# An eight-core macaron block: the fetch of the second key pack issued after key product 5 instead of after the fifth pair of value rows

### What is the reference?

```python
x = L0_attn_x                                   # (2, 1024, 256)
x = x + 0.5 * ffn(layernorm(x))
x = x + attn(layernorm(x))
x = x + 0.5 * ffn(layernorm(x))

def attn(x):
    # lora_linear: x @ W.T + b + 0.5 * (x @ Bm.T) @ Am.T
    q, k, v = (split(lora_linear(x, ...)) for each of q, k, v)   # 16 heads of 16 features
    scores = einsum('bhqd,bhkd->bhqk', q, k) * 16 ** -0.5
    out = einsum('bhqk,bhkd->bhqd', softmax(scores), v)
    return lora_linear(merge(out), Wo, bo, Bo, Ao)
```

### Which lines change?

One condition in ScalarE's walk through the front. The fetch was issued after the step ("rows", 4), the fifth of the twelve; it is now issued after ("key", 5), the tenth. The order on the other engines, the fetch itself and what it waits for are as before.

```diff
             else:
                 beside(kind, i, bank)
-            if (kind, i) == ("rows", 4):
+            if (kind, i) == ("key", 5):
                 proj.load_pack(act, dram, 1, k_packs[1])
             for f, piece in WIDEN_BEHIND.get((kind, i), ()):
                 proj.widen_on_scalar(act, wide[f], f, piece)
```

### Where does the old version spend its time?

The page is one execution under the profiler, slowest core; times in us unless marked ns, Lnnn a source line. Parts: engine busy times, 40 slices in busy tenths (PEclk is TensorE's granted clock), DMA queues, the critical chain, the costliest instruction groups (busy, mean ns, idle before and its releaser), DMA issues.

```text
span 433.1 us, 7096 instructions; the slowest of 8 cores (422.1 to 433.1 us)
## 1 busy us (share of the span) xinstructions
PE 402.0 (93%) x2538; PEld 308.3 (71%) x2538; DVE 310.0 (72%) x649; ACT 205.0 (47%) x423; POOL 108.7 (25%) x136
## 2 busy tenths in 40 slices
PE   4895999999999999999999778899999999999796
PEld 4884887888888778888888655566656555556696
DVE  2599778868597967979647558777677877633675
ACT  1472344432344233443336323677777888743332
POOL 0654351041003133031000040023215467221220
PEclk9997999999999999999999995999999999969999
DMA  7910124001000100001341198220750320000000
GB/s 215 307 37 24 50 83 161 2 0 50 0 1 2 48 2 24 1 2 54 141 154 42 65 237 279 75 74 8 220 192 2 99 73 28 2 0 2 0 2 24
DMA packets 17458, 30.14 MB, mean 70 GB/s; under 512 B 1872, under 2 KB 9360, under 8 KB 17424
## 3 DMA queue, kind: packets, MB, share of 16 engines
q1 hardware_dynamic: 14560, 20.79, 15.0%
q10 hardware_dynamic: 2672, 8.39, 5.9%
q0 software_dynamic: 192, 0.52, 0.5%
HBM read 18.91 MB, written 10.75 MB: 68 GB/s over the span
## 4 chain that ended last, share of the span: by engine, by line
PE 79%; DVE 8%; DMA 5%; issue 3%; ACT 3%; SPq 1%; POOL 0%; ACTq 0%; DVEq 0%
PE front_ps L1659 7%; PE front_ps L1644 6%; PE ffn_gate_ps L48 6%; PE ffn_gate_ps L49 5%; PE ffn_gate_ps L50 5%; PE ffn_out_ps L703 5%; PE ffn_out_ps L705 5%; PE ffn_out_ps L704 5%; PE ffn_up_ps L50 4%; PE ffn_up_ps L48 4%; PE ffn_up_ps L49 4%; PE max_ps L1621 4%; PE front_ps L1574 2%; DMA k_stack<-x_sb 2%; DMA ffn_hidden<-in_keys 2%
## 5 line engine op out<-in xcount | busy, mean ns | idle before, releaser
L1792 DVE TENSOR_REDUCE maxima<-max_ps 128x2 f32<-128x1024 f32 x64 | 77.6, 1221 | 16.0 <-PE max_ps L1621 15.9
L810 ACT ACTIVATE ffn_tanh<-ffn_gate_ps 128x512 f32<-128x512 f32 x48 | 28.8, 599 | 108.0 <-PE ffn_gate_ps L50 108.0
L1722 ACT ACTIVATE probs<-front_ps 128x512 f32<-128x512 f32 x128 | 69.1, 594 | 10.8 <-PE front_ps L1644 9.7
L1045 DVE SCALAR_TENSOR_TENSOR ffn_gated<-ffn_tanh,ffn_gate_ps 128x512 f32<-128x512 f32 x48 | 32.9, 685 | 38.1 <-ACT ffn_tanh L810 38.1
L1659 PE MATMUL front_ps<-probs,values 128*32 128x256 f32 x512 | 41.4, 395 | 0.7 <-ACT probs L1722 0.4
L703 PE MATMUL ffn_out_ps<-ffn_hidden_hi,block 128*128 128x512 f32 x96 | 40.5, 422 | 0.0
L704 PE MATMUL ffn_out_ps<-ffn_hidden_hi,block 128*128 128x512 f32 x96 | 38.3, 399 | 0.0
L705 PE MATMUL ffn_out_ps<-ffn_hidden_lo,block 128*128 128x512 f32 x96 | 38.3, 399 | 0.0
L888 POOL TENSOR_TENSOR ffn_mix<-ffn_row_exp,ffn_expo 128x512 f32<-128x512 f32 x16 | 16.4, 1043 | 80.7 <-DVE ffn_row_exp L1012 80.7
L1036 DVE TENSOR_TENSOR ffn_hidden_lo<-ffn_hidden,ffn_hidden_hi 128x512 fp32r<-128x512 f32 x48 | 36.3, 756 | 0.1
L1527 POOL TENSOR_TENSOR inverse_sum<-turned,minus_one 128x4 f32<-128x4 f32 x15 | 15.3, 1017 | 75.7 <-ACT turned L1583 75.7
(11 more groups left out here) (301 smaller groups left out, 993.8 us busy)
## 6 DMA issues: line engine op xcount, KB each, us to landing
k_stack<-x_sb SPq DMA_DIRECT2D x12, 256.0 KB, 2.4
k_stack<-wide_blocks SPq DMA_DIRECT2D x12, 256.0 KB, 2.8
x_sb<-in_x SPq DMA_DIRECT2D x4, 512.0 KB, 8.8
k_stack<-v_rows SPq DMA_DIRECT2D x4, 512.0 KB, 5.0
x<-x_sb SPq DMA_DIRECT2D x4, 512.0 KB, 2.9
wide_blocks<-k_stack SPq DMA_DIRECT2D x1, 2048.0 KB, 9.1
k_pack<-k_stack ACTq DMA_DIRECT2D x1, 2048.0 KB, 10.0
ffn_xhi<-k_stack ACTq DMA_DIRECT2D x1, 2048.0 KB, 9.9
```

What stands on the lines that cost most here:

```text
L1045: v.scalar_tensor_tensor(out=gated[:, :], in0=tanh[:, u % 2, :], scalar=1.0, in1=gate_ps[:, u % 2, :], op0=ALU.add, op1=ALU.mult).then_inc ...
L1722: act.activation(probs[:, pair % PROBS, j, :], score_ps[:, n % RING, :], ACT.Exp, scale=SCORE_SCALE).then_inc(ring_out, 1)
L1792: v.reduce_max(maxima[:, g % 2, m // 2, m % 2, :], max_ps[:, m % 2, :, :], axis=AXIS_X).then_inc(pair_max, 1)
```

### How long did it take before?

| what | value |
|---|---|
| median of 3 runs | 431.93 us (431.58 to 432.51) |
| profiled execution, its time | 434.87 us |
| profiled execution, span of the slowest core (core 7) | 433.1 us |
| spans of cores 0 to 7 | 427.0, 425.3, 428.5, 426.3, 423.7, 425.3, 422.1, 433.1 us |
| mean granted TensorE clock, cores 7 and 6 | 0.972 and 0.984 |
| TensorE busy on core 7 | 402.0 us (93%) |
| VectorE, ScalarE, GpSimd busy | 310.0, 205.0, 108.7 us |
| fetch of pack 1, issue to landing | 10.0 us, issued at 258.0 us |
| first TensorE instruction that reads pack 1 | 289.0 us |

### What was expected?

ScalarE's wait for stores was taken to bound the front on core 7: 18.70 - 13.2 = 5.5 us gained, about 2.5 if the clock falls; 5 us taken, giving 427.0 us, range 424.3 to 430.3.

### What happened to the run time?

New time over old: 0.9967, so close to no change.

The changed kernel takes 0.9967 of the time before, with a 95% interval of 0.9954 to 0.9980: 430.6 us against 431.78 us in the median, about 1.4 us less by the ratio (0.0033 * 431.8). Timed again on another chip it came to 0.9969 (0.9941 to 0.9998). The ratios compare only executions in the faster of two clock states that the chip shows, while the medians take in all of them. Faster, then, but by less than a third of the 4.9 us that was forecast.

The account below looks back on a forecast made before the run.

Parts of the forecast that it names:

- ScalarE's wait for the stores bounds the front: Core 7, after value rows 4: ScalarE idles 4.29 us until the stores of keys 2 and 3 land, holding up query 2.
- the clean path takes 13.2 us from value rows 4 to the first exponentials: Front of core 7: without any wait this stretch takes about 13.2 us in place of 18.70, a gain of 5.5 us.
- the next limit: In the front without the wait, VectorE, busy 4.69 us of 5, sets the pace at about 13.2 us.
- Nothing is added: Fetch of pack 1: starts some 2 to 4 us later, takes about 10, is first needed 20 us after.
- the collision: Fetch runs with first maxima's transfer and key 5's store; TensorE starves at group 0: 433.5 us; slower by over 0.2%: 0.07.
- the clock would stay up: TensorE on core 7 in the front: 5.5 us gained if its clock stays up, about 2.5 us if it falls.
- core 7's gain is the gain of the kernel: Core 7's gain, taken as 5 us, should reach the end; other cores gain 1 to 5 us and end earlier.

### Why was the prediction right in its direction and wrong in its size?

**The main cause.** The change removed one wait and made another. ScalarE no longer stops for the stores of keys 2 and 3, but its 2 MB fetch of pack 1 now collides with a small urgent transfer: SyncE brings group 0's row maxima, 2 KB in all, to where the first scores read them. The fetch used to be issued 6 to 8 us ahead of that transfer; issued behind key 5 it goes 0.8 us ahead of it. The maxima then flew 7.21 us on the slowest core (from the start of the second transfer's issue to its landing, as all flights here), TensorE waited for them 0.84 to 2.73 us on all eight cores, and on six of them its clock fell behind the wait. With the fetch issued one step further back, behind the last value rows, the maxima flew 1.6 us, no core waited for them there, and the kernel took 0.9918 of the time before and not 0.9969; with a quarter of the fetch left at key 5 and the rest behind the last value rows, 0.9893. So of some 3.6 to 4.6 us that lay in this place, the change kept about 1.4.

**That ScalarE's wait for the stores bounds the front: right.** With the wait put back alone and the fetch out of the way, the kernel took 432.77 us against 430.49 without it: 2.3 us by the ratios (1.0054). That is the price of the wait by itself, with 2.6 us of idle time in ScalarE's stream on average; the forecast had put 5 us on it, about twice as much.

**That the clean path takes 13.2 us from value rows 4 to the first exponentials: right.** It took 13.05 us on average with the fetch behind the last value rows, and 13.26 with a quarter of it at key 5. VectorE, which the prediction took for the next limit there, held the chain of waits for 5.7 us in one piece on core 1 of the first of these runs. The changed kernel took 14.51, since the new wait of 1.58 us on average lies in that path.

**"Nothing is added": wrong, and this step failed.** The prediction looked at when the fetch's data are needed (it never was late: it landed at 270.5 us and was first read at 286.7) and not at what flies beside it. It did name the collision, as the way to a slower kernel with 433.5 us, and put 0.07 on any slower kernel. The collision came on every core in both executions of the changed kernel that were profiled, and it cost part of the gain, not all of it. The numbers to see it coming stood in the trace of before. On core 7 the maxima's transfer was issued at 265.82 us and needed at 271.5, a slack of 5.7 us, when the fetch had 2.2 us left. On core 5 it was issued when the fetch had 7 us left, flew 5.6 us, and TensorE waited 0.89 us for it. The change puts the same transfer at the start of the fetch on every core. The store of key 5, which the prediction named beside the fetch, is not the cause: with it issued right behind the maxima and the fetch away, they flew 1.6 us.

The Trainium skill, in "DMA: Bandwidth & Descriptors", section "Issuing engines are not separate DMA queues", says that DMAs started by different engines run on the same 16 DMA engines and interleave there. The runs agree: SyncE's 2 KB were slowed by ScalarE's 2 MB, 6.2 us in flight on average over the cores against 1.6 without it. Its section "Queues, rings and completion order" adds that a DMA engine drains a whole packet, typically 9 to 17 descriptors, from one ring before it turns to the next, so that a small transfer can stand in line behind a large one. The trace agrees that the maxima stood in line: their four pieces of 512 bytes took 0.03 us each to move, but the first of them began 4.5 to 6.6 us after the issue beside 2 MB, 1.9 to 2.5 us beside 512 KB, and 1.3 to 1.4 us with no fetch in flight. How many pieces of the fetch an engine took as one packet, no run here shows.

**That the clock would stay up: right on one core, wrong on seven.** TensorE's half clock came behind a stretch in which it had starved, before and after alike, though not behind every one. Before, it came on cores 0, 2 and 7, whose ScalarE had waited 3.65, 3.67 and 4.29 us for the stores, and not on core 3 with 3.87. In the changed kernel it came on six of eight between 265 and 275 us, 0.9 to 1.8 us after the wait for the maxima, and on a seventh ahead of that wait; the two groups behind the first exponentials took 11.18 us in place of 10.17. With the fetch behind the last value rows and no wait in the front, the granted clock was 1.00 on all eight cores from 260 to 275 us; with a quarter of the fetch left at key 5 it fell on two, each behind a wait for VectorE of 1.3 to 1.4 us. The Trainium skill, in "TensorE: Matmul & The Clock Gate", section "What's actually happening", has the same two levels, 1.2 and 2.4 GHz, with the half one the state that idleness brings. The traces agree for every fall in the front. Ahead of the front the traces of all four experiments show something else on cores 4 to 7: the granted clock was 0.81, neither of the two levels, for 15.2 us between 206 and 226 us. On core 4 of the run with the fetch behind the last value rows TensorE was busy 5.00 us of every 5 in that time. The four experiments share it, so it does not bear on how they compare.

**That core 7's gain is the gain of the kernel: too coarse.** Its stretch of 18.70 us was the longest of eight (mean 16.40), so the clean path is worth 5.5 us on that core and 3.3 us on the mean of all. Its end also held a second fall of the clock, to 0.85 between 380 and 400 us, far from the change: from group 2's maxima to the issue of the output it took 147.9 us against 144.6 to 145.9 on the other seven. The execution profiled before took 434.87 us where the median was 431.9. In the profiled execution after, core 1 was the slowest with 427.6 us, and before it had waited only 2.86 us for the stores. Once the fetch was kept off group 0's maxima, the gain was 3.6 us (2.3 to 4.7) with the fetch moved whole and 4.6 us (3.3 to 6.0) with a quarter of it at key 5. So of the 3.5 us that the forecast of 4.9 us had too much, some 2.2 are the collision; how much of the rest is core 7, and how much is noise, is not shown.

### What carries over to other kernels?

When a large transfer is moved, look not only at when its data are needed but at which small transfers will fly beside it, and at how soon their readers ask for them: here a transfer of 2 KB with 5.3 us of slack was late behind 2 MB. Where a big fetch has time to spare, as this one had 16 us, issue it, or most of it, behind the small urgent transfer. Look then at the next small transfer too: with the fetch moved one step back, the following group's maxima flew 5.5 to 6.6 us and TensorE waited 0.2 to 1.3 us for them. Take a gain from the mean over all cores and from several executions, since the slowest core of one profile holds accidents that lie elsewhere.

### What was not expected of the hardware?

Two transfers of 1 KB each from SBUF to SBUF flew 5.3 to 7.2 us on the eight cores while 2 MB were fetched on another engine's queue, and TensorE waited for them each time. With nothing else issued just ahead of them they flew 1.6 us. With 512 KB in flight at the same place, and the same count of DMAs ahead, they flew 1.8 to 2.4 us, and no core waited. And a wait of 0.8 to 2.7 us on TensorE, with slack around it, was followed on six of eight cores by a granted clock of 0.50 to 0.93 in one of the next stretches of 5 us.
